# Half-tile adds between indirect DMAs, four scatters in flight, all planes loaded at once, 13 early batches

**Profile.** One profiled execution on the slowest core, in us unless ns is written; L12 is line 12 of the kernel. 1 busy time (PEld: TensorE's weight loads), 2 busy tenths in 40 slices (PEclk: granted clock), 3 DMA queues, 4 the chain that ended last, 5 costly groups with the idle time before them and its releaser, 6 DMA issues.

```text
span 345.8 us, 6739 instructions
## 1 busy us (share of the span) xinstructions
PE 290.6 (84%) x1988; PEld 249.3 (72%) x1988; DVE 244.0 (71%) x619; ACT 142.1 (41%) x297; POOL 203.8 (59%) x317
## 2 busy tenths in 40 slices
PE   4996768899999999999418998999999999999200
PEld 4893346687777777877308998999999997779100
DVE  5766788957777777777406998999999977772321
ACT  3494332044444444444303544555546534442000
POOL 4000000388888788875840888888887888863051
PEclk9997675569999999999856999999999999999755
DMA  7973000011111111164130897889888711115392
GB/s 251 340 260 102 0 0 18 9 52 60 58 58 60 56 58 58 62 211 144 51 88 17 221 262 234 239 233 277 237 253 253 242 47 47 46 40 182 100 343 103
DMA packets 33749, 46.43 MB, mean 134 GB/s; under 512 B 5472, under 2 KB 22368, under 8 KB 33728
## 3 DMA queue, kind: packets, MB, share of 16 engines
q1 hardware_dynamic: 28608, 36.19, 34.4%
q0 software_dynamic: 4544, 9.84, 8.1%
q10 hardware_dynamic: 576, 0.15, 0.2%
HBM read 27.17 MB, written 17.68 MB: 130 GB/s over the span
## 4 chain that ended last, share of the span: by engine, by line
PE 75%; DVE 9%; DMA 5%; POOL 5%; issue 3%; ACT 1%; POOLq 0%; SPq 0%; DVEq 0%; ACTq 0%
PE bank L526 15%; PE bank L697 10%; PE bank L547 7%; PE bank L571 7%; PE bank L685 5%; PE bank L686 5%; PE bank L687 5%; PE bank L480 4%; PE bank L561 4%; PE bank L670 3%; DMA y_plane<-rows_y 2%; DMA x_tile<-slots_x 2%; PE bank L587 2%; POOL slots_x L443 2%; PE bank L533 2%
## 5 line engine op out<-in xcount | busy, mean ns | idle before, releaser
L443 POOL DMA_INDIRECT slots_x<-xn,slot_i x64 | 63.4, 991 | 76.5 <-DVE slot_i L1078 61.3
L453 POOL DMA_INDIRECT rows_y<-xn,row_i x78 | 80.1, 1027 | 22.7 <-POOL row_i L451 21.4
L769 ACT ACTIVATE feat<-z_sb 128x512 f32<-128x512 f32 x64 | 39.9, 631 | 72.7 <-DVE z_sb L936 72.5
L929 DVE TENSOR_REDUCE neg_max<-bank 128x16 f32<-128x512 f32 x64 | 43.8, 686 | 28.3 <-PE bank L526 28.2
L685 PE MATMUL bank<-xT_high,w_high 128*128 128x256 f32 x156 | 48.2, 309 | 1.2 <-DVE w_low L1173 1.2
L686 PE MATMUL bank<-xT_low,w_high 128*128 128x256 f32 x156 | 44.9, 288 | 0.0
L687 PE MATMUL bank<-xT_high,w_low 128*128 128x256 f32 x156 | 44.6, 286 | 0.0
L936 DVE TENSOR_TENSOR z_sb<-bank,neg_max 128x512 f32<-128x512 f32 x64 | 42.5, 683 | 1.4
L697 PE MATMUL bank<-w_tile,hidden 128*128 128x128 f32 x312 | 41.2, 275 | 0.0
L526 PE MATMUL bank<-w_feat,xT_stage 128*128 128x512 f32 x80 | 40.1, 603 | 0.0
L697 PEld LDWEIGHTS bank<-w_tile,hidden 128*128 128x128 f32 x312 | 38.2, 191 | 0.1
(11 more groups left out here) (141 smaller groups left out, 486.5 us busy)
## 6 DMA issues: line engine op xcount, KB each, us to landing
w_tile<-w_expert_dram SPq DMA_DIRECT2D x39, 384.0 KB
slots_x<-zeros SPq DMA_DIRECT2D x39, 144.0 KB, 2.2
x_tile<-slots_x SPq DMA_DIRECT2D x39, 130.0 KB
y_plane<-rows_y SPq DMA_DIRECT2D x16, 256.0 KB, 4.2
acc<-x_dram SPq DMA_DIRECT2D x8, 256.0 KB, 5.2
out_dram<-acc SPq DMA_DIRECT2D x8, 256.0 KB, 3.7
xT_stage<-xnT SPq DMA_DIRECT2D x10, 128.0 KB, 2.1
rows_y<-xn,row_i POOLq DMA_INDIRECT x78
```

The costliest lines, as they stand in the source:

```text
L443: pool.indirect_dma_start(slots_x, bass.IndirectOffsetOnAxis(slot_i[k][:, i:i + 1], 0), xn[:, j, :], None).then_inc(scattered[n % 2], 16)
L453: pool.indirect_dma_start(rows_y, bass.IndirectOffsetOnAxis(row_i[:, k, t:t + 1], 0), y_tile(r, t), None)\
L769: act.activation(feat[par][n][:, :], z_sb[n][:, :], ACT.Exp).then_inc(feat_ready, 1)
L929: dve.tensor_reduce(neg_max[n][:, :], args(n), AX_X, ALU.max, negate=True).then_inc(z_negmax, 1)
```

**Old kernel.**

| what | before |
|---|---|
| time, median of 3 runs (lowest to highest) | 348.25 us (344.46 to 348.62) |
| time of the profiled execution / its span | 347.83 us / 345.8 us |
| TensorE busy, share of the span | 290.6 us, 84% |
| VectorE / ScalarE / GpSimd busy | 244.0 / 142.1 / 203.8 us |
| share of TensorE in the chain that ended last | 75% |
| one batch of attention at the full clock, in the chain of waits | 8.95 us |
| TensorE stops at the end of the early batches / starts with the experts | about 168 / 181 us |
| first late batch begins (chain of waits) | 285.3 us |
| GpSimd's indirect DMAs to `rows_y`, first / last start | 190.5 / 308.1 us |
| eight adds of two planes on GpSimd (L462), mean of one | 1.26 us |

**Reference program.**

```python
x = L0_attn_x                                   # (16, 256, 128)
xn = _layernorm(x)
# attention, per sequence and head (head size 8, 32 features)
q', k' = exp(z - max(z)),  z = (xn @ w_q or w_k) @ proj
kv, k_sum = sum_t k' v,  sum_t k'
att = (q' @ kv) / (q' @ k_sum + 1e-6)
# experts: 3 rounds of Sinkhorn over the router's scores, then the top 2 of 8
y_e = (relu(xn @ wg[e]) * (xn @ wp[e])) @ wo[e] # 128 -> 256 -> 128
moe = sum over the two chosen e of gate_e * y_e
out = x + (att @ w_out + b_out) + (xn + moe)
```

**Modification.** The number of early batches goes from 12 to 13, the scatters in flight from 2 to 4. Behind each scatter GpSimd now adds half a tile of `xn` to `acc`; the bias adds, also in half tiles, move to between the indirect DMAs that send results, and VectorE waits for them ahead of the last projections. The row numbers become integers on VectorE, in the instruction that computed them. The expert weights become one tile, and after the experts the memory of `xn` and of these weights receives the two planes, so that all 16 loads are issued at once and each group has a place and a semaphore of its own.

```diff
...
     LAST_LINKS = 2
-    EARLY = 12
+    EARLY = 13
+    FLIGHT = 4
     PER_BATCH = 6
...
     USED = D + 2
-    PLANES = 3
     SPARE = SLOT_TILES * ST
...
-        w_tile = [sb(f"w_tile{i}", [P, 3 * FF]) for i in range(LOOP)]
+        w_tile = sb("w_tile", [P, LOOP, 3 * FF])
         x_tile = [sb(f"x_tile{i}", [P, 2, USED]) for i in range(LOOP)]
...
         hidden = [sb(f"hidden{i}", [P, FC, ST]) for i in range(2)]
-        row_f = sb("row_f", [P, SLOT_TILES, 2])
         row_i = sb("row_i", [P, SLOT_TILES, 2], I32)
-        y_plane = [[sb(f"y_plane{k}_{i}", [P, GROUP * D]) for i in range(PLANES)] for k in range(TOPK)]
 
...
             sem(n) for n in ("gates_exped", "mask_ready", "counts_ready", "slots_ready", "experts_ready"))
-        scattered = [sem(f"scattered{i}") for i in range(2)]
+        scattered = [sem(f"scattered{i}") for i in range(FLIGHT)]
         w_landed = [sem(f"w_landed{i}") for i in range(LOOP)]
...
         y_sent = [sem(f"y_sent{i}") for i in range(YR)]
-        meta_set, weights_set, row_set = sem("meta_set"), sem("weights_set"), sem("row_set")
+        meta_set, weights_set, bias_added = sem("meta_set"), sem("weights_set"), sem("bias_added")
         w_high_ready, w_low_ready, xT_high_ready, xT_low_ready = (
...
             sem(n) for n in ("xT_ready", "up_ready", "relu_done", "hidden_ready", "y_ready", "y_copied"))
-        planes_landed = [sem(f"planes_landed{i}") for i in range(PLANES)]
+        planes_landed = [sem(f"planes_landed{i}") for i in range(NG)]
         planes_added, group_added = sem("planes_added"), sem("group_added")
...
                 step(2 * i + 1, i, 1)
+            for b in range(EARLY // 2 * 2, EARLY):
+                step(b, b // 2, b % 2)
 
...
             return xn[:, 2 * (r % YR) + t, 0:D]
+
+        def y_plane(k, g):
+
+            whole = (xn, w_tile)[k][:, :, :].rearrange("p j d -> p (j d)")
+            return whole[:, g * GROUP * D:(g + 1) * GROUP * D]
 
...
                     sp.wait_ge(y_ready, k - LOOP + 1)
-                sp.dma_start(w_tile[r][:, :], w_expert[e, :, :].rearrange("a p n -> (a p) n"))\
+                sp.dma_start(w_tile[:, r, :], w_expert[e, :, :].rearrange("a p n -> (a p) n"))\
                     .then_inc(w_landed[r], 16)
...
                 load_weights(*ahead(k, 0, 0))
-            for i in range(2):
-                sp.wait_ge(scattered[i], 16 * NT * TOPK // 2)
+            for i in range(FLIGHT):
+                sp.wait_ge(scattered[i], 16 * NT * TOPK // FLIGHT)
             for k in range(4):
...
             def load_planes(g):
-                if g >= PLANES:
-                    sp.wait_ge(group_added, g - PLANES + 1)
                 cols = slice(g * GROUP * D, (g + 1) * GROUP * D)
                 for k in range(TOPK):
-                    sp.dma_start(y_plane[k][g % PLANES][:, :], planes[k, :, cols]).then_inc(planes_landed[g % PLANES], 16)
+                    sp.dma_start(y_plane(k, g), planes[k, :, cols]).then_inc(planes_landed[g], 16)
 
...
-            for g in range(PLANES):
+            for g in range(NG):
                 load_planes(g)
             for g in range(NG):
-                if g + PLANES < NG:
-                    load_planes(g + PLANES)
                 store_group(g)
...
-            def add_base(n):
-
-                j = n // 2
-                if n % 2 == 0:
-                    pool.tensor_tensor(acc[:, j, :], acc[:, j, :], xn[:, j, 0:D], ALU.add).then_inc(base_added, 1)
-                else:
-                    pool.wait_ge(base_added, n)
-                    pool.tensor_tensor(acc[:, j, :], acc[:, j, :], b_out_sb[:, :], ALU.add).then_inc(base_added, 1)
+            def half_tile(n):
+
+                return n // 2, slice(n % 2 * D // 2, (n % 2 + 1) * D // 2)
+
+            def add_xn(n):
+
+                j, cols = half_tile(n)
+                pool.tensor_tensor(acc[:, j, cols], acc[:, j, cols], xn[:, j, cols], ALU.add).then_inc(base_added, 1)
+
+            def add_bias(n):
+
+                j, cols = half_tile((n + 4 * (EARLY - 1)) % (2 * NT))
+                pool.tensor_tensor(acc[:, j, cols], acc[:, j, cols], b_out_sb[:, cols], ALU.add).then_inc(bias_added, 1)
 
...
                 if k == 1:
-                    for i in range(2):
-                        pool.wait_ge(scattered[i], 16 * NT // 2)
+                    for i in range(FLIGHT):
+                        pool.wait_ge(scattered[i], 16 * NT // FLIGHT)
                     row_after(1)
...
                     n = k * NT + j
-                    if n >= 2:
-                        pool.wait_ge(scattered[n % 2], 16 * (n // 2))
+                    if n >= FLIGHT:
+                        pool.wait_ge(scattered[n % FLIGHT], 16 * (n // FLIGHT))
                     pool.wait_ge(z_shifted, 4 * LOOP_FROM - LEAD + 4 * n // PER_BATCH)
                     pool.indirect_dma_start(slots_x, bass.IndirectOffsetOnAxis(slot_i[k][:, i:i + 1], 0),
-                                            xn[:, j, :], None).then_inc(scattered[n % 2], 16)
-                    add_base(n)
-
-
-            def send_rows(k, q, r):
+                                            xn[:, j, :], None).then_inc(scattered[n % FLIGHT], 16)
+                    add_xn(n)
+
+
+            def send_rows(k):
                 pool.wait_ge(y_copied, k + 1)
                 for t in range(2):
-                    pool.tensor_copy(row_i[:, k, t:t + 1], row_f[:, k, t:t + 1]).then_inc(row_set, 1)
-                    pool.wait_ge(row_set, 2 * k + t + 1)
-                    pool.indirect_dma_start(rows_y, bass.IndirectOffsetOnAxis(row_i[:, k, t:t + 1], 0), y_tile(r, t), None)\
-                        .then_inc(y_sent[r], 16)
-
+                    pool.indirect_dma_start(rows_y, bass.IndirectOffsetOnAxis(row_i[:, k, t:t + 1], 0), y_tile(k, t), None)\
+                        .then_inc(y_sent[k % YR], 16)
+                    n = 2 * k + t
+                    for piece in range(n * NT // SLOT_TILES, (n + 1) * NT // SLOT_TILES):
+                        add_bias(piece)
+
+            pool.wait_ge(acc_added, EARLY - 1)
             for k in range(SLOT_TILES):
-                send_rows(k, k // YR, k % YR)
+                send_rows(k)
 
...
             for g in range(NG):
-                pool.wait_ge(planes_landed[g % PLANES], 2 * 16 * (g // PLANES + 1))
-                pool.tensor_tensor(y_plane[0][g % PLANES][:, :], y_plane[0][g % PLANES][:, :],
-                                   y_plane[1][g % PLANES][:, :], ALU.add).then_inc(planes_added, 1)
+                pool.wait_ge(planes_landed[g], 2 * 16)
+                pool.tensor_tensor(y_plane(0, g), y_plane(0, g), y_plane(1, g), ALU.add).then_inc(planes_added, 1)
 
...
                         mm = pe.matmul(bank[6 + r % 2][:, t * D:(t + 1) * D], hidden[r % 2][:, c, t * P:(t + 1) * P],
-                                       w_tile[r][:, at:at + D], start=(c == 0), stop=(c == FC - 1))
+                                       w_tile[:, r, at:at + D], start=(c == 0), stop=(c == FC - 1))
                 mm.then_inc(y_ready, 1)
...
                 act.wait_ge(w_landed[r], 16 * (q + 1))
-                act.copy(w_high[r % 2][:, :], w_tile[r][:, 0:2 * FF]).then_inc(w_high_ready, 1)
+                act.copy(w_high[r % 2][:, :], w_tile[:, r, 0:2 * FF]).then_inc(w_high_ready, 1)
 
...
                 dve.wait_ge(base_added, 4 * b + 4)
+                if late(b, EARLY - 1) and isinstance(b, int):
+                    dve.wait_ge(bias_added, 2 * NT - 4 * (EARLY - 1))
                 tiles = acc[:, bass.ds(2 * b, 2), :]
...
                 dve.wait_ge(planes_added, g + 1)
+                dve.wait_ge(acc_added, GROUP // 2 * (g + 1))
                 tiles = acc[:, g * GROUP:(g + 1) * GROUP, :].rearrange("p j d -> p (j d)")
-                dve.tensor_tensor(tiles, y_plane[0][g % PLANES][:, :], tiles, ALU.add).then_inc(group_added, 1)
+                dve.tensor_tensor(tiles, y_plane(0, g), tiles, ALU.add).then_inc(group_added, 1)
 
...
                     dve.wait_ge(y_sent[k % YR], 2 * 16 * (k // YR))
-                dve.tensor_tensor(row_f[:, k, :], x_tile[r][:, :, D], spare_row[:, 2 * k:2 * k + 2], ALU.max)
+                dve.tensor_tensor(row_i[:, k, :], x_tile[r][:, :, D], spare_row[:, 2 * k:2 * k + 2], ALU.max)
                 for t in range(2):
...
                     dve.wait_ge(up_ready, 2 * k - 2)
-                dve.tensor_tensor(w_low[r % 2][:, :], w_tile[r][:, 0:2 * FF], w_high[r % 2][:, :].bitcast(F32),
+                dve.tensor_tensor(w_low[r % 2][:, :], w_tile[:, r, 0:2 * FF], w_high[r % 2][:, :].bitcast(F32),
                                   ALU.subtract).then_inc(w_low_ready, 1)
...
```

**Effect.** The kernel now needs 4.2% less time.

The changed kernel takes 333.81 us (median of 6 runs, 329.73 to 335.02), the kernel before 347.46 (6 runs, 344.46 to 348.88). The ratio is 0.958, 95% interval 0.952 to 0.965: 13.7 us faster, where 25.5 us was forecast. The ratio is that of the means, without the one run (335.02 us) that was over 1.5% above the shortest. The profiled execution took 333.39 us, with a span of 331.3 us. Within the changed kernel the shortest run also has the highest mean clock (0.919 at 329.73 us, 0.905 at 335.02).

What follows compares the result with a forecast made beforehand. TensorE was taken to bound the kernel nearly everywhere except the hand-over to the experts and the tail. Hand-over and batch 12.5, clock 3 and tail 10 made 25.5 us off 348.25: 322.5 us predicted, range 315 to 330.

Steps and rivals of the forecast that it cites:

- TensorE's end: End of TensorE's work: 12.5 us earlier from hand-over and thirteenth batch, some 3 us more from faster matmuls.
- The step that failed: Experts: GpSimd loses 78 conversions (16.6 us), gets 64 half-tile adds (15 us), so its sends end well before late attention.
- A half-tile add: GpSimd's add of half a tile: some 0.23 us less than a whole-tile add of 0.47 us.
- The thirteenth early batch: Hand-over to the experts: a batch of 8.95 us fills TensorE's gap and makes the late part one batch shorter.
- The last scatter: End of the scatters ahead of the experts: the last should land near 163 us, instead of 178.1.
- the half tiles: GpSimd's adds behind the scatters: half tiles take some 0.23 us from each of 64 steps, 15 us in all.
- the hand-over and the batch: Ahead of the experts: TensorE reaches them 3.5 us earlier, and the late part is one batch shorter; 12.5 us together.
- The clock: Behind the hand-over: without the standstill that brought the granted clock to 0.50, some 3 us of slow matmuls go.
- The tail's 10 us: After the last projection's add: the last combine starts about 5.3 us later instead of 15.6, 10 us less.
- The combines: Tail: the eight combines run back to back at 0.7 us each.

**Why the prediction was wrong.**

**The main cause.** The change gained 13.7 us instead of 25.5 because GpSimd's sends of results (the indirect DMAs to `rows_y`) moved hardly at all, and the changed kernel ends when they end. The last send started at 304.7 us instead of 308.1, so the two planes of results could not be loaded earlier than that allows, however much earlier TensorE was done. The tail, from the last projection's add to the end, kept 20.2 of its 22.4 us, where 10 us less was forecast. With the bias adds taken out from between the sends (put whole into GpSimd's idle stretch before the first send) the last send started at 280.8 us, the tail was 8.3 us and the kernel took 319.3 us, 28 us under the kernel before. With TensorE kept busy ahead of the experts, which brought its last projection forward by 1.9 us and the sends by only 0.8, the time stayed at 333.4 us.

**Where the measured gain comes from.** Loading all planes at once, put alone into the kernel before, gave 334.0 us against 347.3, nearly the time of the whole change (333.8). There the sends ended 14.7 us ahead of the last projection's add, enough for most of the loads to hide under the late attention, and the tail fell by 11.3 us. The rest of those 13.3 us lay ahead of the experts, where this edit changes no work: the clock came back early in the profiled execution. So this part is worth about 11 us, and the others together 2 to 3. They brought TensorE's end forward and lost most of it again by putting that end close to that of the sends. They were not each put alone into the kernel before.

**The step that failed:** that GpSimd, losing 78 conversions (16.6 us, and the waits behind them) and getting 64 half-tile adds (15 us), ends its sends "well before the late attention does", so that all planes are loaded and added under three late batches. The last send started only 6.4 us ahead of the last projection's add. Three things were wrong in the step.

- A half-tile add was taken as half of a whole one, 0.23 us. It took 0.33 to 0.35: of the 0.46 us of a whole add about 0.20 do not depend on the width (0.454 us for 128 columns, 0.328 for 64, and 0.213 for the conversion of a single column, which the rows of before already showed). So 22 us went in between the sends, not 15.
- The wait behind each conversion did not go with it. A step of the sends took 0.98 + 0.20 + 0.28 = 1.46 us before, the 0.28 being that wait, and 0.98 + 0.03 + 0.33 + 0.17 = 1.51 after. With no add between them it was 1.28 us, since a gap of 0.30 us stays between two indirect DMAs. Removing the conversion was worth 0.18 us a send, not the 0.48 that it and the wait seemed to take.
- The sends' end was never worked out. Their first start could only move as the experts' start did (190.5 to 186.8 us), while TensorE's end moved by a batch more. 78 steps of 1.5 us from 187 end near 305, whatever the attention does. Even without the wrong size this chain had to be followed by its own start and rate.

**The thirteenth early batch** (one more of the attention batches computed ahead of the experts) was forecast to fill the standstill of TensorE there. The half-tile adds behind the scatters, with the four in flight, had already closed that standstill: the last scatter started at 161.5 us, ahead of the end of the twelfth batch. With 12 early batches in the changed kernel the experts and sends started 10 us earlier, the last projection's add came at 308.9 us instead of 311.1, and the kernel took 323.3 us. So the thirteenth batch brought nothing to TensorE's end and cost 10.5 us of time, because it delayed the engine that had become the limit.

**The last scatter** was forecast near 163 us and started at 161.5. The time is about right and the sum behind it is not, which is partly luck: the half tiles gave 0.14 us a step (9 us in all), less than the 15 forecast, and the gap was made up by waits for earlier scatters that went too (4.9 us in all before) and by a stage that began 1.4 us earlier. With two in flight the last one started at 165.5 us and the time was 332.8, so the four in flight changed nothing that counts with 13 early batches.

**TensorE's end** came 12.3 us earlier. The forecast was 12.5 for the hand-over and the batch and 3 more for the clock. The first size fits, with some luck: 4.0 us came ahead of the first expert matmul (3.5 forecast), but 1.4 of them lay ahead of the scatters, where nothing was forecast.

**The clock** was forecast to stay up behind the hand-over, worth 3 us. It did not: TensorE still stopped twice, for 1.3 and 1.2 us, between the last early batch and the first expert matmul, and the granted clock was 0.52 (the 1.2 GHz level) from 180 to 184 us. With matmuls of constants in those stops it stayed at 1.00, and the experts took 97.3 us instead of 100.2, so the size was right. As the added matmuls also delayed them by 1.4 us, the last projection came only 1.9 us earlier, and the kernel still took 333.4 us. The Trainium skill's page "TensorE: Matmul & The Clock Gate", Part 1, says that the throttled state is the default and activity releases it; the trace agrees, with 0.52 behind the stops, 1.00 again once the experts' matmuls had run on, and 1.00 all along where the stops were filled.

**The tail's 10 us** was right in size where its condition held: 11 us for the planes' loads alone in the kernel before. The combines (VectorE's adds of the planes to the result) were forecast at 0.7 us back to back; in the changed kernel five of eight took 1.73 to 1.75. VectorE's combine reads two tensors in SBUF while GpSimd's add reads two as well; made to run one after the other they took 0.68 and 1.26 us, the adds beside the loads and the combines beside the stores. The Trainium skill's page "SBUF — State Buffer", section "Who interferes with whom", has this rule: a VectorE instruction with two SBUF inputs contends with a GpSimd instruction that reads SBUF, and a DMA contends with neither. The trace agrees with both halves. It cost nothing in sum: the kernel with the two apart took 332.4 us (one run).

**What to carry to other kernels.**

Work out the end of every engine's chain by its own start and rate, not only that of the busiest engine; where two chains meet in a tail, bringing one forward pays only up to the other. Before work is moved in between the steps of a chain, price it at the width it will have: the cost of a one-column instruction on that engine is what every piece pays. And work moved ahead of a stage to fill a gap delays everything behind that stage, once the gap is gone.

**What the runs showed of the hardware.**

- GpSimd's float32 adds took 0.33 us for 64 columns, 0.46 for 128 and 1.26 for 512, and a conversion of one column 0.21: some 0.2 us for each instruction.
- An indirect DMA of 128 rows mostly held GpSimd for 0.96 to 0.98 us, at most for 1.5. Two in a row left a gap of 0.30 us, with an add between them 0.03 and 0.17.
- While both worked on SBUF, VectorE's combine went from 0.68 to 1.73 to 1.75 us and GpSimd's add of planes from 1.26 to 1.6 or 1.7.
- Behind two stops of TensorE of 1.3 and 1.2 us, with four transposes between them, the granted clock was 0.52 (the 1.2 GHz level) from 180 to 184 us; with the stops filled it was 1.00.
